# Unit-matrix products on TensorE ahead of and between the steps of five dependent chains

### Which function is being tuned?

```python
x = x + _L0_xattn_ref(ctx, ctx, _layernorm(x), ...)        # softmax(q k^T) v, 6404 keys
x = x + _L0_ffn_ref(_layernorm(x), ...)                    # top-2 of 8 experts, rows gathered and summed back
x = x + _L1_xattn_ref(ctx, ctx, _layernorm(x), mask, ...)  # off = (q Wq + bq) Woff + boff; 5 positions a head
x = x + _L1_ffn_ref(_layernorm(x), ...)                    # top-2 of 8 experts, silu(x W1) * (x W2) @ W3
```

### Which lines change?

A helper `fill(n, bank)` issues n products of the fp32 unit matrix with itself into a bank of the accumulation memory. Calls of it stand at the end of the key loop, ahead of the second turn of the first router, ahead of both expert stages (there behind a new wait for the rows sent), ahead of and between the query and offset products, in the last two batches of the near attention, and between the second router's turn and logits. The wait for the last batch's products moves ahead of the twelve products of the near attention.

```diff
--- before.py
+++ after.py
@@ -1611,6 +1611,11 @@
 
         @block.tensor
         def _(pe):
+            def fill(n, bank):
+
+                for _k in range(n):
+                    pe.matmul(ps[:, bank, 0:P], ea("ident"), ea("ident"), start=True, stop=True)
+
             def turn(n, src=xn, halves=range(NH)):
 
                 for i in range(NTH * halves[0], NTH * (halves[-1] + 1)):
@@ -1718,6 +1723,10 @@
             turn_maxima(0)
             pe.wait_ge(s_qTl, NH)
             for j in range(NJ + LAG):
+                if j == NJ + 1:
+                    pe.wait_ge(s_ph, NJ - 2)
+                if j > NJ:
+                    fill(1, 0)
                 if j < NJ:
                     h, c = divmod(j, NC)
                     n = KEYS[c]
@@ -1874,9 +1883,12 @@
             pe.wait_ge(s_x1, NTH + 1)
             logits(0, la("wr0T"), 0)
             pe.wait_ge(s_x1, TT)
+            fill(5, 2)
             turn(1, rows, [1])
             logits(0, la("wr0T"), 1)
             running_counts(0)
+            pe.wait_ge(s_sent, 16 * 2 * TT)
+            fill(16, 0)
             turn_rows(0)
             for e in range(E + 1):
                 for c in range(FC):
@@ -1889,12 +1901,16 @@
                     if c == 1 and e >= 2:
                         turn_results(e - 2)
             turn_results(E - 1)
+            pe.wait_ge(in_y[0], 16)
+            fill(11, 7)
 
 
             for h in range(NH):
                 turn(2, xn, [h])
+                fill(3, 7)
                 pe.wait_ge(s_lnT, 2 * NH + h + 1)
                 pe.matmul(ps[:, 2 + h, :], la("wqT"), lnT[:, h * HALF:(h + 1) * HALF], start=True, stop=True).then_inc(s_qp, 1)
+                fill(3, 7)
                 pe.wait_ge(s_qps, h + 1)
                 for i in range(NTH * h, NTH * (h + 1)):
                     last = pe.matmul(ps[:, h, (i % 4) * HK:(i % 4 + 1) * HK], qpT[:, i * P:(i + 1) * P], la("woffT"),
@@ -1970,16 +1986,20 @@
                     scores(g)
                 pe.wait_ge(s_wo4, H // SEG)
                 for g in range(NBATCH):
+                    if g == NBATCH - 2:
+                        pe.wait_ge(s_prod, NBATCH)
+                        fill(12, 0)
                     turn_weights(g)
                     if g + BEHIND + 2 < NBATCH:
                         scores(g + BEHIND + 2)
                     if g == NBATCH - 1:
                         near_tile(TT - 2, range(2))
+                    elif g == NBATCH - 2:
+                        fill(2, 0)
                     values(g)
                     if g >= 2 and g % 2 == 0 and g < NBATCH - 2:
                         near_tile(g // 2 - 1)
                 near_tile(TT - 2, range(2, H // SEG))
-                pe.wait_ge(s_prod, NBATCH)
                 near_tile(TT - 1)
             with pe.Else():
                 for i in range(TT):
@@ -2005,6 +2025,7 @@
 
             for h in range(NH):
                 turn(3, rows1[:, 0, :, :], [h])
+                fill(3, 2)
                 logits(1, la("wr1"), h)
             running_counts(1)
             pe.wait_ge(s_eid, 1)
@@ -2013,6 +2034,8 @@
             pe.wait_ge(s_bias, 6)
             pe.wait_ge(s_wh, 5 * E)
             pe.wait_ge(s_wl, 3 * E + 1)
+            pe.wait_ge(s_sent, 16 * 4 * TT)
+            fill(16, 5)
             turn_x(0)
             for j in range(NB + 2):
                 if j + 1 < NB:
```

### What does the profiler show before the change?

The page is one execution under the profiler, slowest core; times in us unless marked ns, Lnnn a source line. Parts: engine busy times, 40 slices in busy tenths (PEclk is TensorE's granted clock), DMA queues, the critical chain, the costliest instruction groups (busy, mean ns, idle before and its releaser), DMA issues.

```text
span 626.7 us, 11181 instructions
## 1 busy us (share of the span) xinstructions
PE 425.6 (68%) x3838; PEld 343.0 (55%) x3838; DVE 449.7 (72%) x871; ACT 301.6 (48%) x640; POOL 349.3 (56%) x246
## 2 busy tenths in 40 slices
PE   5768999999999960089606123766766501999991
PEld 3436888877678750079604022655555401888880
DVE  3697999978899958059636669999997670555552
ACT  2704655666587735056405485667212420454440
POOL 3696777787699915605721278887781064132321
PEclk9987999999999965579955555555555555999996
DMA  8915600000000030171156520111110012200003
GB/s 332 290 71 157 139 2 1 1 2 1 1 1 2 3 133 24 41 211 34 31 189 170 27 48 15 31 30 39 34 34 14 2 34 69 71 15 17 22 12 101
DMA packets 56346, 38.33 MB, mean 61 GB/s; under 512 B 24791, under 2 KB 46769, under 8 KB 55902
## 3 DMA queue, kind: packets, MB, share of 16 engines
q1 hardware_dynamic: 53614, 32.90, 19.0%
q0 software_dynamic: 2528, 3.95, 2.0%
q10 hardware_dynamic: 144, 0.72, 0.4%
HBM read 28.16 MB, written 10.51 MB: 62 GB/s over the span
## 4 chain that ended last, share of the span: by engine, by line
PE 47%; DVE 25%; POOL 9%; issue 8%; DMA 5%; ACT 4%; SPq 1%; POOLq 0%; DVEq 0%; ACTq 0%
PE ps L1637 10%; PE ps L1638 10%; PE ps L1639 10%; DVE att L1386 4%; DVE mx L1008 4%; POOL steps L663 4%; PE ps L1821 4%; DVE ps L1398 3%; PE ps L1666 2%; POOL block_rows L546 2%; POOL chosen_rows L534 2%; PE ps L1799 2%; PE ps L1808 2%; PE ps L1620 1%; DVE steps L1423 1%
## 5 line engine op out<-in xcount | busy, mean ns | idle before, releaser
L635 POOL TENSOR_TENSOR pTl<-pT,pTh 128x512 fp32r<-128x512 f32 (+1 forms) x102 | 130.7, 1294 | 38.9 <-ACT pTh L754 21.7
L753 ACT ACTIVATE pT<-ps 128x512 f32<-128x512 f32 (+1 forms) x102 | 61.2, 600 | 59.6 <-DVE ps L1068 56.5
L663 POOL TENSOR_TENSOR steps<-hat,aseg 128x2080 f32<-128x2080 f32 x15 | 68.8, 4604 | 2.3 <-DVE att L1386 2.3
L1080 DVE TENSOR_TENSOR ps<-ps,pT 128x512 f32<-128x512 f32 x100 | 68.9, 689 | 0.3
L1008 DVE TENSOR_REDUCE mx<-ps 128x1 f32<-128x512 f32 (+2 forms) x64 | 60.6, 970 | 10.8 <-PE ps L1666 10.7
L754 ACT ACTIVATE pTh<-ps 128x512 fp32r<-128x512 f32 (+1 forms) x102 | 61.1, 599 | 0.0
L553 POOL DMA_INDIRECT block_results<-yrow,xg x23 | 22.4, 975 | 67.7 <-DVE yrow L1247 64.9
L1068 DVE TENSOR_TENSOR ps<-ps,nmB 128x512 f32<-128x512 f32 x76 | 52.8, 694 | 9.7 <-PE ps L1639 6.4
L1637 PE MATMUL ps<-pTl,ctxNh 128*128 128x512 f32 (+1 forms) x102 | 40.9, 401 | 2.8 <-POOL pTl L635 2.8
L1637 PE MATMUL ps<-qTl,ctxTh 128*128 128x512 f32 (+1 forms) x102 | 41.6, 408 | 0.7 <-ACT pTh L754 0.7
L584 POOL DMA_INDIRECT expert_rows<-yrow,xg x24 | 24.9, 1038 | 29.7 <-DVE yrow L1261 21.4
(11 more groups left out here) (287 smaller groups left out, 1190.2 us busy)
## 6 DMA issues: line engine op xcount, KB each, us to landing
w<-in_w SPq DMA_DIRECT2D x3, 2048.0 KB, 8.5
vwin<-window_values SPq DMA_DIRECT2D x128, 26.0 KB
ctxT<-in_ctxT SPq DMA_DIRECT2D x3, 1024.0 KB, 9.7
block_rows<-blank SPq DMA_DIRECT2D x1, 1495.0 KB, 14.1
chosen_rows<-blank SPq DMA_DIRECT2D x1, 1440.0 KB, 6.5
xg<-chosen_rows SPq DMA_DIRECT2D x8, 144.0 KB, 2.2
expert_rows<-blank SPq DMA_DIRECT2D x1, 1024.0 KB, 9.5
ypair<-expert_rows SPq DMA_DIRECT2D x2, 512.0 KB, 4.3
```

What stands on the lines that cost most here:

```text
L635: pool.tensor_tensor(pTl[0:n, j % NPB, :], pT[0:n, j % NPB, :], pTh[0:n, j % NPB, :].bitcast(F32), ALU.subtract).then_inc(s_pl, 1)
L663: pool.tensor_tensor(*weighted(g), ALU.mult).then_inc(s_hw, 1)
L753: act.activation(pT[0:n, j % NPB, :], ps[0:n, j % 3, :], ACT.Exp).then_inc(s_p, 1)
L1080: dve.tensor_tensor(ps[0:n, 4 + h, :], ps[0:n, 4 + h, :], pT[0:n, j % NPB, :], ALU.add).then_inc(s_sum, 1)
```

### What were the times without the change?

| what | before |
|---|---|
| time, median of 3 | 630.32 us |
| profiled execution: time, span | 628.65 us, 626.7 us |
| TensorE busy | 425.6 us (68%), 3838 matrix products |
| VectorE, GpSimd, ScalarE busy | 449.7, 349.3, 301.6 us |
| mean granted TensorE clock, 200 to 240 us | 0.79 |
| 260 to 275, 275 to 305 us | 0.52, 1.00 |
| 305 to 315, 315 to 530 us | 0.85, 0.50 |
| 530 to 540, 540 to 590 us | 0.81, 1.00 |
| TensorE share of the chain that ended last | 47% |

### Faster or slower?

Faster: a run takes 0.84% less time than it did.

The changed kernel takes 624.53 us, the median of five executions (624.1 to 626.97), against 630.38 us before, also of five; the ratio is 0.9916, with a 95% interval of 0.9899 to 0.9933. That is 5.85 us less. The forecast was 2.5 us less. The profiled execution took 624.10 us (before 628.65), its span is 622.3 us (before 626.7).

The account below looks back on a forecast made before the run. Five chains were taken to wait on TensorE at half clock. Terms -2.0 (offsets), -3.0 (near attention), +0.5 and +2.3 (expert stages), -0.3 (first chain) sum to -2.5 us: 627.8 us, range 624.0 to 631.5.

Parts of the forecast that it names:

- the end of the near attention: TensorE waits from 473.2 to 477.1 us; twelve products overrun about 1, work behind runs up to twice as fast: 3.0 us gained.
- First chain: End of the first attention: two products may hold the clock past 223 us, or five cost time; 0.3 us gain taken.
- The losing branch: First attention's end: five added products at half clock delay the second turn by 2 us.
- the offsets: Eleven products ahead nearly fit; query and offset products then run at full clock, first half's positions leave 2.0 us earlier.
- the expert stages: Sixteen products ahead of each take about 6.3 us, clock rising after some 4.5; stages lose 0.5 and 2.3 us.
- all five: The five chains said to wait on TensorE in turn, at granted clock 0.50 from about 312 to 533.8 us.
- One of its rows: Near attention's end: the projection (3.17 us), listed with the turns and logits, runs up to twice as fast.

### Why was the prediction wrong?

The direction was right, the size was not: 2.5 us were forecast and 5.85 measured (624.53 us for 630.38, ratio 0.9916, interval 0.9899 to 0.9933).

**The main cause of the gain** is the doubled TensorE clock in stretches where the chain waited on TensorE at half clock. The clearest is the end of the near attention: from 474 to 487 us the granted clock is 1.00 and was 0.50, and the way from VectorE's last weighting to the second router's logits takes 12.74 us for 16.51, of which 1.0 is an idle time of TensorE that the profile puts down to its own issuing. With the products of that place alone the kernel took 626.74 us for 630.58, 3.8 us less. The profiles bear out only part of this size: three other kernels without products there took 14.07 or 14.08 us, 1.2 to 1.3 more than with them, as they had no such idle time and the clock rose ahead of the first logits. Next comes the end of the first attention, 10.81 us for 12.59 in the two profiles. With the products of that place alone the kernel took 627.95 us, but its profile shows no gain there. The timed executions agree with the clock as the cause: over the span the changed kernel was granted 0.796 to 0.804, and of 52 executions of the kernel before the 26 with 0.765 or more took 629.4 us in the mean, the other 26 took 631.6.

**First chain, the end of the first attention: the step that failed.** The forecast called it a toss-up, two products holding the clock past 223 us for up to 2 us or five slow products costing 2, and took a gain of 0.3. It gained 1.8 us, with the clock at 1.00 to 231 us. That it held was in part luck: of four profiled executions with the two products three held. The losing branch was also mis-sized: with the five products alone the kernel took 628.25 us for 630.58, and its profile has them at half clock, the second turn ending 1 us later, not 2, and the logits behind it at full clock, 1.03 us for 1.85. Of the 3.3 us by which the forecast was short, 1.5 lie here, 0.8 at the near attention and 2.1 in no stretch (below); the offsets and the expert stages take back 1.0. The forecast's setting was wrong for this chain and the next as well: it placed the half clock of all five from 312 to 533.8 us, but these two run at 0.50 from 223 us on and up to 274.5 us.

**The end of the near attention: right mechanism, small size.** The forecast had twelve products overrunning by 1 us and 3.0 us gained. They took 4.57 us, the clock rose while they ran, and the turn behind them started 0.6 us after VectorE's weighting, 0.5 us later than before; the gain between the two profiles was 3.8 us. One of its rows failed, though: the projection was to run up to twice as fast and took 3.06 us for 3.17, and the loads of its weights, every fourth element of a row, take 326 ns, for 328 at half clock; and 1.0 us of the gain is the vanished idle time, which the forecast didn't have.

**The offsets: a little less than forecast.** Forecast 2.0 us, measured 1.3. The query and offset products halved as forecast (1.12 us each for 2.08 and 2.00), and the first half's positions were ready 1.8 us sooner after the results' load; but their store and reload took 10.8 us for 10.3, so 0.5 us was given back there. These products were never run alone; but the three profiles with them took 27.9 to 28.6 us here, the five without 29.6 to 30.5.

**Ahead of the expert stages: a loss, in the right place.** The forecast had sixteen products at 6.3 us, the clock rising 4.5 us after their start, and 0.5 and 2.3 us lost. An added product took 0.50 us at half clock (five in 2.48) and 0.28 at full clock (three in 0.83), for the forecast's 0.53 and half of it. The 4.5 us was an estimate; in the trace that the forecast read the rises came 6.9 and 4.1 us after the two stages' first turns. In the changed kernel the products took 5.3 and 5.7 us, the clock rising after 3.1 and 3.9 (5.7 with these two groups alone, in the first stage), and between the two profiles 0.9 and 2.2 us were lost. With these two groups alone the kernel took 631.09 us for 630.66, a ratio of 1.0014 with 1 inside its interval. Yet taking them out of the changed kernel made it 626.22 us, slower, not faster. In that profile the clock fell at 485 us, just ahead of the second router's logits, and that stretch took 15.4 us for 12.7. So the groups act on more than their own stretches, which the forecast's sum by stretches could not have; that they do it by shifting where the clock's fall meets later work is argued from one profiled execution each.

**Taking one execution's clock for the kernel's.** The forecast priced what the expert stages get back, 3 us in the first and little in the second, which "ran at full clock by 533.8 already", from the one profile it had. There the rise came 6.9 us after the first stage's first turn; in four other profiled executions without products there it came 10 to 11 us after, and the way from the rows' load to the load of the results took 55.9 to 56.3 us for the 54.5 of the profile that the forecast read. That profile's execution, 628.65 us, was 1.7 us shorter than its timed median, the changed one's only 0.4: this difference of 1.3 us, and 0.8 us that the changed profile was already ahead before any added product, chance by the spread of the eight profiles there (1.2 us), were in no term of the sum. With the 3.7 us of the stretches they make 5.8. The total is not chance: six more executions of the changed kernel, beside 17 of the kernel before, took 624.37 us for 630.66.

Equal work did not get an equal clock: the kernel before spread from 627.6 to 633.8 us over 52 executions, and the same records up to 223 us were followed by a fall in one execution and by full clock in another. What sets the moment of a fall or a rise no run shows.

What stays open: in which stretch the five products alone gained 2.3 us in the timed executions, which were granted a higher clock (0.769 for 0.765); what ended TensorE's idle 1.1 us at the near attention; and why the products of the first chain and of the near attention gain 2.6 and 3.8 us alone, but with those of the offsets beside them only 4.4, until the two groups of sixteen join; the intervals are about 1.3 us to either side.

### What carries over to other kernels?

Where a chain waits on TensorE at half clock, products of no use, put into TensorE's idle time just ahead of it, can be worth more than they cost: 14 and twice three of them gained 3.8 us here. They belong where another engine is the one waited for (3.8 us of idle time for twelve); ahead of a transfer of 2.2 to 2.65 us, sixteen products of 5.3 to 6.5 us by themselves gave back what they gained (631.09 us for 630.66). Read the clock's rises and falls from several profiled executions before pricing such a change: one execution's rise came 6.9 us after its stage's first turn, that of four others 10 to 11.

### What did the runs show of the hardware that was not expected?

A weight load of a 128x128 fp32 matrix product (not of a transpose) takes 191 to 193 ns at a granted clock of 1.00 and 325 to 334 at 0.50 in the logits and the added products, whose weights lie side by side, but 326 and 328 ns where they are every fourth element of a row: the projection with such weights took 3.06 us at the high clock and 3.17 at the low one. No run changed the step alone.

With the added products the times also lay closer together. The kernel before ranged over 627.6 to 633.8 us, the changed one over 624.1 to 627.2, nine of its eleven executions within 624.1 to 624.9 us; the stretches of its two profiles, on two occasions, agree within 0.3 us. And equal work was followed by different clocks: 3.65 us of TensorE time between 219 and 223 us, in the same 22 records, was followed by a mean granted clock of 1.00 over the next 8 us in one execution, and of 0.51 over the next 7 us in another.
